# One signal of TensorE per step in three pipelined loops of a routed-expert kernel, with the transposes put ahead of the down product in two of them

## The chip, the cores and the metric

The kernel runs on one core of a Trainium2 chip. The metric is the time of one execution on the device in microseconds (us), the median of several runs.

## The reference

Four blocks follow each other, each with a residual and a layer norm, on 4 x 512 = 2048 tokens of width 128: a gated state-space mixer, a mixture of 64 experts (inner width 88, eight experts per token, and two shared experts), an attention with 16 heads of 8, and an MLP with weights of +1 and -1. The change lies in the second block:

```
logits = x @ gate_w.T
scores = jax.nn.sigmoid(logits)
...
rw = jnp.zeros((T, E), dtype=scores.dtype).at[jnp.arange(T)[:, None], topk_idx].add(topk_w)
...
def _mlp(x, gw, uw, dw):
    return jax.nn.silu(x @ gw.T) * (x @ uw.T) @ dw.T
...
expert_out = jax.vmap(lambda gw_, uw_, dw_: _mlp(x, gw_, uw_, dw_))(Wg, Wu, Wd)
routed = jnp.einsum('eth,te->th', expert_out, rw)
shared = _mlp(x, Sg, Su, Sd)
out = (routed + shared).reshape(B, S, H)
```

## The kernel before, in words

The tokens are 16 tiles of 128 rows. Each engine has its own instruction stream written out by hand, and semaphores are all that orders the streams against each other; there is no scheduler. TensorE is PE, VectorE DVE, ScalarE ACT, GpSimd POOL, and SP issues most DMAs.

The expert block has three parts on PE, one after the other.

**The dense tile** (`dense_expert`, lines 1510 to 1539): the first tile goes through all 64 experts, two at a time, in 32 pairs and 35 steps. In step i PE multiplies the tile with gate and up weights of pair i (G, L1526, one matmul of 352 columns), multiplies pair i-3 with its down weights (D, L1531), and transposes the gated rows of pair i-2 (T, L1538). ACT makes the silu of pair i (L701) and copies the transposed rows out of PSUM (`hmT`, L705); DVE multiplies silu, up half and routing weight (L998). DVE's part is interleaved with the routing of the second half of the tokens (`route(1)`, L1018 to L1108).

**The shared tiles** (`shared_expert`, lines 1541 to 1561): all 16 tiles go through the shared experts in 18 steps; in step t PE does G of tile t (L1546), T of tile t-1 (L1552) and D of tile t-2 (L1559). ACT does silu (L715) and the `hmT` copy (L718), DVE the product `hm` (L982), the addition into `xb` (L986), and after the steps 6, 8, 9 and 11 some work on the routing weights (L1117 to L1125).

**The expert loop** (`pe_pair`, `act_pair`, `dve_pair`): the rows routed to experts lie in DRAM in blocks of 128 rows of one expert. POOL scatters them there by indirect DMA (`xd`, L542, 120 calls), SP loads them back four blocks at a time (`xin`, a part of `big`; L390, L409) and stores the results (`ob`, a part of `big`, to `od`; L394), and POOL gathers the results per token (L558). Two blocks are a pair, one pair a step: steps 4 to 133. In step s PE does, in this order,

- D, the down products of pair s-6 (L1604), after waits for `th_copied` and for `acc_done` (ACT has emptied that PSUM bank of two steps before),
- T, the transposes of the gated rows of pair s-4 (L1612), after a wait for `hm_ready`,
- G, the gate and up products of pair s-2 (L1617), after a wait for `x_copied`,
- X, the transposes of the rows of pair s (L1627), after a wait for their load.

Each of the four signals a semaphore of its own (`d_ready`, `th_ready`, `gu_ready`, `xt_ready`). In a step ACT waits for D and copies it into `ob` (L731), waits for T and copies it into `hmT` (L737), waits for G and makes the silu (L741). DVE makes `hm` (L1148), copies X into `xbT` (L1152), and from step 80 on adds a gathered row (`add_row`, L1169) and in each second step does a part of the routing weights (`weights_of`).

Work of the next block is put beside the late steps. From step 112 on (`EARLY`) ACT clears a part of the attention's store in the steps 112 and 113 (`blank`, L769). In the steps 116, 118 and 120 PE does, between D and T, the transposes of the first sequence (x, L1661) and its query and key products (q, k, L1667), into the PSUM bank that D of the next step writes. It waits ahead of each for `acc_done` of the D of the step before, and ahead of the next step's D until ACT has copied the bank (x: L754, one copy; q and k: L762 and L763, two). In `act_pair` these copies (`beside(s)`) come right behind the copy of D. DVE splits q and k in the steps 120 and 122 (`qk_part`, L1182 to L1188). SP writes the parts to DRAM, loads the first stack of queries and keys, issues the store of the pairs 122 and 123 and then signals `stack_ready`, for which the attention scores that PE puts behind step 130 (L1712) wait.

The second half's results are gathered by POOL once all stores of the loop have landed.

Of the kernel before, what the change touches and what calls it, by code (L numbers as in the profile page):

```python
# [11 lines left out]
P = 128  # L12
# [20 lines left out]
def build(nc, x, layer_in, layer_state, w_out, b_out,  # L33
# [4 lines left out]
    NT = T // P  # L38
# [5 lines left out]
    I = I2 // 2  # L44
# [82 lines left out]
    with ExitStack() as ctx:  # L127
# [159 lines left out]
        xt_ready, x_copied, s_sh = sem("xt_ready"), sem("x_copied"), sem("s_sh")  # L287
        gu_ready, sg_ready, hm_ready = sem("gu_ready"), sem("sg_ready"), sem("hm_ready")
        th_ready, th_copied, d_ready, acc_done = sem("th_ready"), sem("th_copied"), sem("d_ready"), sem("acc_done")
        dg_ready, dsg_ready, dhm_ready = sem("dg_ready"), sem("dsg_ready"), sem("dhm_ready")  # L290
        dth_ready, dth_copied, dense_ready = sem("dth_ready"), sem("dth_copied"), sem("dense_ready")
# [51 lines left out]
        def _(sp):  # L343
# [44 lines left out]
            def quad_in(r, body, src, at):  # L388
                sp.wait_ge(xt_ready, body * 8 + (2 * r + 2))
                sp.dma_start(xin[:, r], src[:, bass.ds(at, 1)].rearrange("p a j m -> p (a j) m")).then_inc(ld[r], 16)  # L390
# [42 lines left out]
            sp.wait_ge(d_ready, NT + (BLOCKS[0] + untouched * TILES[1]) // 2)  # L433
# [6 lines left out]
            sp.wait_ge(d_ready, NT + NPAIR)  # L440
# [200 lines left out]
        def _(act):  # L641
# [49 lines left out]
            for i in range(E // 2 + 2):  # L691
                if i in ACT_BESIDE:
                    if ACT_BESIDE[i] == "scores":
                        scores(1)
                    else:
                        turned(B + ACT_BESIDE[i])
                if i < E // 2:
                    act.wait_ge(dg_ready, i + 1)
# [4 lines left out]
                if i >= 2:  # L703
                    act.wait_ge(dth_ready, i - 1)
# [7 lines left out]
            for t in range(NT + 2):  # L712
                if t < NT:
                    act.wait_ge(gu_ready, t + 1)
                    act.activation(sg[:, t % 2], ps[:, 2 + t % 2, 0:I2].rearrange("p (a i) -> p a i", a=2), ACT.Silu).then_inc(sg_ready, counted(t))  # L715
                if 1 <= t <= NT:
                    act.wait_ge(th_ready, t)
# [3 lines left out]
            def act_pair(s, u, earlier=0, beside=None):  # L721

                static = isinstance(s, int)
                if not static or DN + SKIP <= s:
# [4 lines left out]
                    act.wait_ge(d_ready, s + (NT - DN + 1))  # L730
# [4 lines left out]
                if not static or TH + SKIP <= s < NPAIR + TH:  # L735
                    act.wait_ge(th_ready, s + (NT - TH + 1))
                    act.activation(hmT[0:KI, (u - TH) % 2], ps[0:KI, 4 + (u - TH) % 2, 0:2 * P].rearrange("p (a i) -> p a i", a=2),  # L737
                                   ACT.Copy).then_inc(th_copied, 1)
                if not static or GU + SKIP <= s < NPAIR + GU:
                    act.wait_ge(gu_ready, s + (NT - GU + 1))  # L740
# [1232 lines left out]
```

## Time and profile before

| | us |
|---|---|
| median of three runs (651.83 to 659.26) | 653.27 |
| the profiled execution's own time | 656.46 |
| its span, first to last instruction | 654.7 |

A row of the timeline gives start, duration, engine, line, operation, tensors and count of merged instructions; in brackets the idle time before it and what ended it. A matmul's end is modelled. PE's records come in twice the number of float32 matmuls. A later matmul may start before the modelled end of the one before it; what counts for PE's pace is the distance from start to start. A row of the windows gives the stretch, its length, the busy us (count) of PE, PEld, DVE, ACT and POOL, the granted clock as a share of full speed, the DMA share and GB/s.

### The profile page before, as it was taken

Reading aid. Unit: us, or ns where it says so; the run is one execution under the profiler, and the core shown is the slowest. Engines: PE = TensorE matmul, PEld = TensorE weight load, DVE = VectorE, ACT = ScalarE, POOL = GpSimd, SP = SyncE. Lnnn points to the kernel's source line nnn. Section 1 sums busy time; section 2 is a strip of 40 time slices with the busy share of each in tenths; the row PEclk is TensorE's granted clock in tenths of the full one; section 3 lists DMA queues with packets and bytes.
Section 4 is the critical chain, followed back from the end, with each engine's and each line's share of the span. In section 5 each row is a group of like instructions: output and inputs, shape, how many; then the busy total and the mean of one; then the engine's idle time right before and its main releaser. Section 6 shows DMA issues by size and latency. Waiting matters only on the chain.

```text
span 654.7 us, 13130 instructions
## 1 busy us (share of the span) xinstructions
PE 588.2 (90%) x3712; PEld 367.2 (56%) x3713; DVE 483.6 (74%) x1238; ACT 400.3 (61%) x900; POOL 372.9 (57%) x401
## 2 busy tenths in 40 slices
PE   4958898999999999998859999798999999898994
PEld 2436666699999999997722232232232334344542
DVE  4887663666656667776897888698878886779886
ACT  3613544456666666676595778476677777866541
POOL 5107777777777377756357877877364000245552
PEclk9969899999999999999986999799999999999998
DMA  8999971277776788876552442153123100000001
GB/s 256 409 310 253 342 273 52 94 213 221 224 222 189 208 220 218 228 204 172 166 139 69 116 124 70 33 155 84 38 85 91 38 1 3 2 0 2 17 17 33
DMA packets 98716, 91.52 MB, mean 140 GB/s; under 512 B 9872, under 2 KB 83696, under 8 KB 97776
## 3 DMA queue, kind: packets, MB, share of 16 engines
q1 hardware_dynamic: 90704, 75.01, 38.5%
q0 software_dynamic: 7680, 15.74, 8.9%
q8 instruction: 21, 0.34, 0.2%
q10 hardware_dynamic: 288, 0.23, 0.2%
q14 instruction: 23, 0.19, 0.1%
HBM read 45.14 MB, written 45.61 MB: 139 GB/s over the span
## 4 chain that ended last, share of the span: by engine, by line
PE 61%; DVE 18%; POOL 10%; issue 5%; ACT 4%; DMA 2%; POOLq 0%; DVEq 0%; ACTq 0%
PE ps L1617 11%; PE ps L1604 8%; PE ps L1732 6%; PE ps L1722 6%; PE ps L1712 4%; PE ps L1612 4%; PE ps L1627 4%; DVE mx L1226 4%; POOL arena L558 3%; PE ps L1531 3%; PE ps L1526 3%; DVE arena L1344 2%; DVE xt L910 1%; PE ps L1546 1%; DVE arena L1336 1%
## 5 line engine op out<-in xcount | busy, mean ns | idle before, releaser
L1226 DVE TENSOR_REDUCE mx<-ps 128x2 f32<-128x1024 f32 x128 | 150.6, 1217 | 32.6 <-PE ps L1712 32.1
L803 ACT ACTIVATE big<-ps 128x512 f32<-128x512 f32 x256 | 141.3, 597 | 46.1 <-PE ps L1722 43.2
L542 POOL DMA_INDIRECT xd<-xt,idx x120 | 121.2, 1010 | 38.8 <-issue 35.8
L1617 PE MATMUL ps<-arena,xbT 128*128 x496 | 94.9, 314 | 0.0
L1722 PE MATMUL ps<-arena 128*128 128x512 bf16 (+1 forms) x256 | 87.8, 397 | 5.3 <-ACT big L803 4.4
L558 POOL DMA_INDIRECT big<-od,idx x72 | 71.4, 991 | 34.2 <-issue 19.9
L1148 DVE TENSOR_TENSOR hm<-sg,ps 128x176 f32<-128x176 f32 x124 | 41.8, 337 | 62.6 <-ACT sg L741 62.4
L1712 PE MATMUL ps<-arena 125*128 125x512 bf16 (+1 forms) x256 | 71.5, 393 | 10.0 <-DVE mx L1226 9.8
L1604 PE MATMUL ps<-arena,hmT 96*128 x496 | 77.0, 278 | 1.2 <-ACT hmT L737 1.1
L731 ACT ACTIVATE big<-ps 128x256 f32<-128x256 f32 x124 | 47.6, 384 | 47.6 <-PE ps L1604 47.1
L1617 PEld LDWEIGHTS ps<-arena,xbT 128*128 128x128 f32 x496 | 74.1, 190 | 0.9 <-issue 0.8
L1732 PE MATMUL ps<-big,keep 128*32 128x512 f32 x512 | 70.6, 624 | 0.0
L1722 PEld LDWEIGHTS ps<-arena 128*128 128x128 bf16 (+1 forms) x256 | 20.9, 98 | 86.9 <-issue 42.3
L1604 PEld LDWEIGHTS ps<-arena,hmT 96*128 96x128 f32 x496 | 65.2, 191 | 4.1 <-issue 2.5
L558 POOL DMA_INDIRECT arena<-od,idx x48 | 46.7, 974 | 30.7 <-DMA od<-big 14.6
L486 POOL TENSOR_SCALAR rstd<-mv 128x4 f32<-128x4 f32 x20 | 5.4, 271 | 97.3 <-DVE mv L903 97.2
L1794 PE MATMUL ps<-arena 128*128 128x512 bf16 x240 | 54.1, 379 | 2.3 <-DVE arena L1336 2.3
L741 ACT ACTIVATE sg<-ps 128x176 f32<-128x176 f32 x124 | 39.4, 318 | 21.6 <-PE ps L1617 17.2
L1152 DVE COPY xbT<-ps 128x256 f32<-128x256 f32 x124 | 51.8, 417 | 0.8 <-PE ps L1627 0.8
L1612 PE MATMUL ps<-idf,hm 128*96 128x128 f32 x248 | 47.7, 273 | 2.5 <-DVE hm L1148 2.5
L1712 PEld LDWEIGHTS ps<-arena 125*128 125x128 bf16 (+1 forms) x256 | 23.6, 100 | 46.8 <-DVE mx L1226 20.7
L1627 PE MATMUL ps<-idf,big 128*128 128x128 f32 x248 | 47.4, 273 | 0.9 <-issue 0.6
(222 smaller groups left out, 997.9 us busy)
## 6 DMA issues: line engine op xcount, KB each, us to landing
big<-xd SPq DMA_DIRECT2D x62, 256.0 KB
od<-big SPq DMA_DIRECT2D x62, 256.0 KB, 2.5
arena<-scr SPq DMA_DIRECT2D x96, 96.0 KB
xd<-zeros SPq DMA_DIRECT2D x1, 8192.0 KB, 29.5
xd<-zeros SPq DMA_DIRECT2D x1, 7680.0 KB, 29.7
arena<-w_gu SPq DMA_DIRECT2D x4, 1408.0 KB, 23.7
arena<-w_d SPq DMA_DIRECT2D x4, 768.0 KB, 19.3
scr<-places SPq DMA_DIRECT2D x8, 384.0 KB, 2.5
```

Of the source, the lines that this page charges most:

```text
L542: pool.indirect_dma_start(out=xd[f], out_offset=bass.IndirectOffsetOnAxis(ap=idx[:, t, k:k + 1], axis=0), in_=xt[:, t], in_offset=None).th ...
L558: pool.indirect_dma_start(out=slot[:, k], out_offset=None, in_=od[f], in_offset=bass.IndirectOffsetOnAxis(ap=idx[:, t, k:k + 1], axis=0)). ...
L803: act.activation(ering[:, HG * (mt % 2) + h], ps[:, 4 + h % 2, :], ACT.Exp, scale=SCALE).then_inc(exp_ready, 1)
L1226: v.tensor_reduce(mx[:, k, TB * h + 2 * a:TB * h + 2 * a + 2], ps[:, 2 * a:2 * a + 2, :], AX_X, ALU.max).then_inc(s1_free, 1)
L1604: ins = pe.matmul(ps[:, 6 + (u - DN) % 2, M * a:M * a + M], hmT[0:KI, (u - DN) % 2, a], wd_s[0:KI, bass.ds(expert(2 * (u - DN) + a), 1), : ...
L1612: ins = pe.transpose(ps[0:KI, 4 + (u - TH) % 2, P * a:P * a + P], hm[:, (u - TH) % 2, a], idf[:])
L1617: ins = pe.matmul(ps[:, 2 + (u - GU) % 2, I2 * a:I2 * a + I2], xbT[:, (u - GU) % 2, a], wgu_s[:, bass.ds(expert(2 * (u - GU) + a), 1), :]. ...
L1627: ins = pe.transpose(ps[:, u % 2, P * a:P * a + P], xin[:, quad, 2 * part + a], idf[:])
L1712: ins = pe.matmul(ps[:, c, :], flat(kst[0:KM, head(i, h), P * c:P * c + P]), flat(qst[0:KM, head(i, h), :]), start=True, stop=True)
L1722: pe.matmul(ps[:, 4 + h % 2, :], flat(qst[:, head(i, h), P * mt:P * mt + P]), flat(kst[:, head(i, h), :]), start=True, stop=True).then_inc ...
L1732: ins = pe.matmul(ps[32 * h:32 * h + 32, 6, :], vs[:, k, mt, h], ering[:, HG * (mt % 2) + h], start=(mt == 0), stop=(mt == TB - 1))
L1794: ins = pe.matmul(ps[:, n % FC, :], w, h1[b % 2][:, part, kk] if layer else xp[:, part, L * b:L * b + L], start=(kk == 0 and part == 0), s ...
```

## The change

Each step of the three parts signals once, on its last matmul that others wait for: `dense_step`, `tile_step` and `pair_step` take the place of ten semaphores. What waited for one of the four parts of a step now waits for that step's signal. In the dense tile and the shared tiles T is put ahead of D, and the signal comes behind T: D is signalled by the next step's. In the expert loop PE's order stays (D, T, G, X) and the signal sits on X. ACT waits once a step; in `act_pair` the order becomes `hmT`, silu, copy of D, `beside`. The remaining waits for `d_ready` on SP and ACT are renumbered.

```diff
@@ dense_expert
-                        pe.matmul(ps[:, 1 + i % 3, 0:2 * I2], xT[:, 0:P], wgu_s[:, 2 * i:2 * i + 2, :].rearrange("p e n -> p (e n)"),
-                                  start=True, stop=True).then_inc(dg_ready, 1)
+                        ins = pe.matmul(ps[:, 1 + i % 3, 0:2 * I2], xT[:, 0:P], wgu_s[:, 2 * i:2 * i + 2, :].rearrange("p e n -> p (e n)"),
+                                        start=True, stop=True)
+                    if 2 <= i < E // 2 + 2:
+                        pe.wait_ge(dhm_ready, i - 1)
+                        for a in range(2):
+                            ins = pe.transpose(ps[0:KI, 4 + 2 * (i % 2), P * a:P * a + P], dhm[:, (i - 2) % 3, a], idf[:])
+                    if i < E // 2 + 2:
+                        ins.then_inc(dense_step, 1)
                     if i >= 3:
                         pe.wait_ge(dth_copied, i - 2)
...
-                    if 2 <= i < E // 2 + 2:
-                        pe.wait_ge(dhm_ready, i - 1)
-                        for a in range(2):
-                            ins = pe.transpose(ps[0:KI, 4 + 2 * (i % 2), P * a:P * a + P], dhm[:, (i - 2) % 3, a], idf[:])
-                        ins.then_inc(dth_ready, 1)
@@ shared_expert
-                        ins.then_inc(th_ready, counted(t - 1))
+                    if t <= NT:
+                        ins.then_inc(tile_step, 1)
...
-                        ins.then_inc(d_ready, counted(t - 2))
+                        if t == NT + 1:
+                            ins.then_inc(tile_step, 1)
@@ DVE, shared tiles
-                    v.wait_ge(d_ready, t - 1)
+                    v.wait_ge(tile_step, min(t + 2, NT + 2))
@@ act_pair
+                if not static or GU + SKIP <= s:
+                    act.wait_ge(pair_step, s + 1)
+                if not static or TH + SKIP <= s < NPAIR + TH:
+                    act.activation(hmT[0:KI, (u - TH) % 2], ps[0:KI, 4 + (u - TH) % 2, 0:2 * P].rearrange("p (a i) -> p a i", a=2),
+                                   ACT.Copy).then_inc(th_copied, 1)
+                if not static or GU + SKIP <= s < NPAIR + GU:
+                    act.activation(sg[:, (u - GU) % 2], ps[:, 2 + (u - GU) % 2, 0:2 * I2].rearrange("p (a i) -> p a i", a=2)[:, :, 0:I],
+                                   ACT.Silu).then_inc(sg_ready, 1)
                 if not static or DN + SKIP <= s:
...
-                    act.wait_ge(d_ready, s + (NT - DN + 1))
                     act.activation(ob[:, quad, 2 * part:2 * part + 2], ps[:, 6 + (u - DN) % 2, 0:2 * M].rearrange("p (a m) -> p a m", a=2),
                                    ACT.Copy).then_inc(acc_done, 1)
                 if beside is not None:
                     beside(s)
@@ pe_pair
-                    ins.then_inc(d_ready, 1)
...
-                    ins.then_inc(th_ready, 1)
...
-                    ins.then_inc(gu_ready, 1)
...
-                    ins.then_inc(xt_ready, 1)
+                if not static or SKIP <= s:
+                    ins.then_inc(pair_step, 1)
```

On ACT, in the steps 116 to 118 of the expert loop, the order before is (`places` and `sc` are the two copies of q):

```order
L731 ACTIVATE big<-ps 128x256 [waits d_ready,stq3]
L754 ACTIVATE xT<-ps 128x512 [waits s_tr]
L737 ACTIVATE hmT<-ps 96x256 [waits th_ready]
L741 ACTIVATE sg<-ps 128x176 [waits gu_ready]
L731 ACTIVATE big<-ps 128x256 [waits d_ready]
L737 ACTIVATE hmT<-ps 96x256 [waits th_ready]
L741 ACTIVATE sg<-ps 128x176 [waits gu_ready]
L731 ACTIVATE big<-ps 128x256 [waits d_ready,stq0]
L762 ACTIVATE places<-ps,b_qk_s 128x512 [waits s_qk]
L763 ACTIVATE sc<-ps,b_qk_s 128x512
```

and now, in the same steps (`big` is `ob` here):

```order
L727 ACTIVATE hmT<-ps 96x256 [waits pair_step]
L730 ACTIVATE sg<-ps 128x176
L737 ACTIVATE big<-ps 128x256 [waits stq3]
L752 ACTIVATE xT<-ps 128x512 [waits s_tr]
L727 ACTIVATE hmT<-ps 96x256 [waits pair_step]
L730 ACTIVATE sg<-ps 128x176
L737 ACTIVATE big<-ps 128x256
L727 ACTIVATE hmT<-ps 96x256 [waits pair_step]
L730 ACTIVATE sg<-ps 128x176
L737 ACTIVATE big<-ps 128x256 [waits stq0]
L760 ACTIVATE places<-ps,b_qk_s 128x512 [waits s_qk]
L761 ACTIVATE sc<-ps,b_qk_s 128x512
```

The copies of x and q stood behind a wait for D alone; now they stand last in the step, behind the wait for the whole step and three other instructions.

On PE, two steps of the dense tile before (G, D, T):

```order
L1526 MATMUL ps<-arena,xT 128x352 [waits dhm_ready]
L1531 MATMUL ps<-arena,hmT 128x128 [waits dth_copied]
L1531 MATMUL ps<-arena,hmT 128x128
L1538 MATMUL ps<-idf,big 96x128 [waits dhm_ready]
L1538 MATMUL ps<-idf,big 96x128
L1526 MATMUL ps<-arena,xT 128x352 [waits dhm_ready]
```

and now (G, T, D):

```order
L1520 MATMUL ps<-arena,xT 128x352 [waits dhm_ready]
L1525 MATMUL ps<-idf,big 96x128 [waits dhm_ready]
L1525 MATMUL ps<-idf,big 96x128
L1531 MATMUL ps<-arena,hmT 128x128 [waits dth_copied]
L1531 MATMUL ps<-arena,hmT 128x128
L1520 MATMUL ps<-arena,xT 128x352 [waits dhm_ready]
```

The transposes moved past the down products and past the wait for `dth_copied`.

## Rows read from the trace of the kernel before

**Rows 1.** The page: the chain that ended last, share of the span by engine.

```profile
PE 61%; DVE 18%; POOL 10%; issue 5%; ACT 4%; DMA 2%; POOLq 0%; DVEq 0%; ACTq 0%
```

**Rows 2.** PE behind an idle stretch (timeline), and windows: busy us, granted clock, DMA.

```profile
71.00 1.22 PE L1531 MATMUL ps<-arena,hmT 96*128 96x128 f32 x4 [2.28 <-ACT hmT L705]
...
71.00:73.60 2.60, 2.60 (x8) 2.05 (x9) 2.50 (x13) 0.54 (x2) 1.92 (x3) 0.50 1.03 355
...
133.50:286.00 152.50, 152.31 (x1215) 149.68 (x1214) 100.41 (x283) 98.01 (x304) 111.75 (x108) 1.00 0.78 215
```

**Rows 3.** Timeline, one step of the expert loop: start us, duration us, instruction.

```profile
250.07 0.61 PE L1604 MATMUL ps<-arena,hmT 96*128 x4
...
250.52 0.38 PE L1612 MATMUL ps<-idf,hm 128*96 128x128 f32 x2
...
250.74 0.76 PE L1617 MATMUL ps<-arena,xbT 128*128 x4
...
251.34 0.38 PE L1627 MATMUL ps<-idf,big 128*128 128x128 f32 x2
...
251.56 0.61 PE L1604 MATMUL ps<-arena,hmT 96*128 x4
```

**Rows 4.** Timeline of POOL, the first gather of the second half.

```profile
332.15 0.98 POOL L558 DMA_INDIRECT arena<-od,idx  x1 [14.57 <-DMA od<-big]
```

**Rows 5.** Timeline of PE, steps 118 and 119: q, T, and the next step's D.

```profile
300.55 1.02 PE L1667 MATMUL ps<-xT,w_qkv_s 128*128 128x512 f32 x2
301.42 0.38 PE L1612 MATMUL ps<-idf,hm 128*96 128x128 f32 x2
...
303.14 0.71 PE L1604 MATMUL ps<-arena,hmT 96*128 x4 [0.53 <-ACT hmT L737]
```

**Rows 6.** Timeline of ACT, the copies of x and q.

```profile
297.67 0.60 ACT L754 ACTIVATE xT<-ps 128x512 f32<-128x512 f32 x1 [1.46 <-PE ps L1661]
...
301.62 0.69 ACT L762 ACTIVATE places<-ps,b_qk_s 128x512 bf16<-128x512 f32 x1 [0.42 <-PE ps L1667]
302.20 0.68 ACT L763 ACTIVATE sc<-ps,b_qk_s 128x512 f32<-128x512 f32 x1
```

**Rows 7.** Timeline of ACT where its instructions follow each other without a wait.

```profile
294.30 0.37 ACT L737 ACTIVATE hmT<-ps 96x256 f32<-96x256 f32 x1
294.56 0.31 ACT L741 ACTIVATE sg<-ps 128x176 f32<-128x176 f32 x1
294.76 0.39 ACT L731 ACTIVATE big<-ps 128x256 f32<-128x256 f32 x1
295.02 0.40 ACT L737 ACTIVATE hmT<-ps 96x256 f32<-96x256 f32 x1
```

**Rows 8.** Timeline, steps 120 to 125: DVE's first `hm`, a row addition, PE's T behind DVE.

```profile
308.15 0.34 DVE L1148 TENSOR_TENSOR hm<-sg,ps 128x176 f32<-128x176 f32 x1 [2.08 <-ACT sg L741]
...
311.37 1.70 DVE L1169 SCALAR_TENSOR_TENSOR tmp<-big,wk,tmp 128x128 f32<-128x128 f32 x1
...
317.57 0.42 PE L1612 MATMUL ps<-idf,hm 128*96 128x128 f32 x2 [1.65 <-DVE hm L1148]
```

**Rows 9.** Timeline of PE and SP, steps 129 and 130: first scores, store.

```profile
325.79 0.60 PE L1712 MATMUL ps<-arena 125*128 125x512 bf16 x2
...
324.88 0.40 SPq L394 DMA_DIRECT2D od<-big  x1
```

**Rows 10.** Timeline: end of the dense tile, a shared tile's DVE work, start of the loop.

```profile
104.47 0.71 PE L1531 MATMUL ps<-arena,hmT 96*128 96x128 f32 x4 [0.47 <-ACT hmT L705]
...
116.39 1.22 DVE L1117 SCALAR_TENSOR_TENSOR ra<-rb,sc 128x1024 f32<-128x1024 f32 x1
...
126.85 0.93 SPq L409 DMA_DIRECT2D big<-xd  x2
...
130.48 0.44 PE L1627 MATMUL ps<-idf,big 128*128 128x128 f32 x2 [0.38 <-DVE xb L986]
```

**Rows 11.** The page's DMA issues: KB each, median us from issue to landing.

```profile
od<-big SPq DMA_DIRECT2D x62, 256.0 KB, 2.5
```

More of the change, by code:

```diff
@@ L286, in build @@
         rows_back, comb, summed, s_wk = sem("rows_back"), sem("comb"), sem("summed"), sem("s_wk")
[L287 to L291, printed above, removed]
+        pair_step, x_copied, s_sh = sem("pair_step"), sem("x_copied"), sem("s_sh")
+        tile_step, sg_ready, hm_ready = sem("tile_step"), sem("sg_ready"), sem("hm_ready")
+        th_copied, acc_done = sem("th_copied"), sem("acc_done")
+        dense_step, dsg_ready, dhm_ready = sem("dense_step"), sem("dsg_ready"), sem("dhm_ready")
+        dth_copied, dense_ready = sem("dth_copied"), sem("dense_ready")
         s_pads, s_under = sem("s_pads"), sem("s_under")
@@ L432, in _ @@
                 write_parts(sp, 0, o)
-            sp.wait_ge(d_ready, NT + (BLOCKS[0] + untouched * TILES[1]) // 2)
+            sp.wait_ge(pair_step, DN + (BLOCKS[0] + untouched * TILES[1]) // 2)
             for o in range(2):
@@ L439, in _ @@
                 quad_out(r, sum(BODIES) - 1, oq[1], QUADS[1] - 4 + r)
-            sp.wait_ge(d_ready, NT + NPAIR)
+            sp.wait_ge(pair_step, DN + NPAIR)
             for o in range(2):
@@ L696, in _ @@
                         turned(B + ACT_BESIDE[i])
+                act.wait_ge(dense_step, i + 1)
                 if i < E // 2:
-                    act.wait_ge(dg_ready, i + 1)
                     if i >= 3:
@@ L734, in act_pair @@
                     beside(s)
[L735 to L740, printed above, removed]
-                    act.activation(sg[:, (u - GU) % 2], ps[:, 2 + (u - GU) % 2, 0:2 * I2].rearrange("p (a i) -> p a i", a=2)[:, :, 0:I],
-                                   ACT.Silu).then_inc(sg_ready, 1)
             for s0 in (0, 8):
@@ L775, in _ @@
             act.wait_ge(s_under, 1)
-            act.wait_ge(d_ready, NT + (BLOCKS[0] + untouched * TILES[1]) // 2)
+            act.wait_ge(pair_step, DN + (BLOCKS[0] + untouched * TILES[1]) // 2)
             def beside(s):
@@ L995, in dense @@
                 if i >= 3:
-                    v.wait_ge(dth_ready, i - 2)
+                    v.wait_ge(dense_step, i)
                 for a in range(2):
@@ L1150, in dve_pair @@
                 if not static or SKIP <= s < NPAIR:
-                    v.wait_ge(xt_ready, s + 1)
+                    v.wait_ge(pair_step, s + 1)
                     v.tensor_copy(xbT[:, u % 2], ps[:, u % 2, 0:2 * P].rearrange("p (a m) -> p a m", a=2)).then_inc(x_copied, 1)
@@ L1417, in _ @@
             pe.wait_ge(s_idf, 16)
-            pe.sem_inc(xt_ready, SKIP)
+            pe.sem_inc(pair_step, SKIP)
             def turn(k, src):
@@ L1505, in _ @@
                 to_y(c)
-            def counted(t):
-                return 1 + (SKIP if t == NT - 1 else 0)
             def dense_expert(beside):
@@ L1545, in shared_expert @@
                     if t < NT:
-                        pe.matmul(ps[:, 2 + t % 2, 0:2 * I2], xT[:, P * t:P * t + P], wsh_s[:], start=True, stop=True).then_inc(gu_ready, counted(t))
+                        ins = pe.matmul(ps[:, 2 + t % 2, 0:2 * I2], xT[:, P * t:P * t + P], wsh_s[:], start=True, stop=True)
                     if t == 1:
@@ L1597, in pe_pair @@
                 static = isinstance(s, int)
+                ins = None
                 if not static or DN + SKIP <= s:
```

7 lines of the change are left out of this document (3 added, 4 removed).

## The prediction

> **What bounds the kernel now.** I read the page's chain first: PE holds 61% of it [rows 1], and in the expert loop it is nearly all of it. The windows say why: from 133.5 to 286.0 us PE is busy 152.31 of 152.50 us at a granted clock of 1.00, the full level of 2.4 GHz [rows 2]. So I went to the timeline of one step. PE starts D, T, G, X at 250.07, 250.52, 250.74 and 251.34 and the next D at 251.56: distances of 0.45, 0.22, 0.60 and 0.22, a step of 1.485 us (as many us as over longer stretches), with no gap. ACT and DVE wait for it [rows 3]. Behind the loop POOL's gathers follow the last stores: it starts them at 332.15 after 14.57 us of idleness that a store ended [rows 4]. They hold up the attention, so what the loop's end loses goes through to the end of the kernel. The change has to be read as: where does PE, which never waited, now wait.
>
> **What signals cost.** Three of four signals of a step go, for 124 pairs. q's product has no signal inside it: its 1024 columns (two passes of 512) take 0.87 us from its start to that of T [rows 5], 0.85 ns a column. A step of the loop has 8 x 128 + 4 x 176 = 1728 columns and takes 1.485 us, 0.86 ns a column [rows 3]. Signals leave no trace in the pace, so I take 0. The other end: at the full level and two cycles a column 1728 columns are 1.44 us, so at most 0.045 us a step, 124 x 0.045 x 3/4 = 4.2 us, and some 0.5 in the first two parts.
> The Trainium skill, page "TensorE: Matmul & The Clock Gate", section "The cost: per-tile semaphore tail", speaks for the change: increments of matmuls that each signal serialize, at 26.3 ns each. As an estimate by that page, 3 x 124 x 0.0263 = 9.8 us would go. The trace does not agree, since the whole surplus of a step over 1.44 us is 45 ns for four signals.
>
> **The loop's ordinary steps.** Call E the moment at which X's modelled end lies, 0.16 us behind the next D's start (251.34 + 0.38 = 251.72 against 251.56); ACT starts 0.05 after such an end (q's copy at 301.62 against 300.55 + 1.02 = 301.57) [rows 3, 5, 6]. Now ACT does all three copies behind E: `hmT` at E + 0.05, silu 0.26 later, `ob` 0.20 later, 0.39 long [rows 7]: done at E + 0.90, seen by PE at some E + 0.95. D two steps on starts at E - 0.16 + 1.485 = E + 1.32, so 0.37 us are left. DVE's `hm` starts at E + 0.65 (silu's 0.31 and 0.03), with its own 0.34 done at 0.99 [rows 7, 8]; T two steps on comes at E - 0.16 + 1.485 + 0.45 = 1.78. It fits too. I cost these steps at 0; what hides it is that cover of 0.37 us.
>
> **The steps with x, q and k.** Here the cover is gone: PE waits within one step for copies that ACT now makes last. What is queued behind the waiting matmul is all of PE, and nothing else runs there.
> - x: its copy starts 0.26 behind that of `ob` (as 295.02 against 294.76 [rows 7]), at E + 0.51 + 0.26 = 0.77, and takes 0.60 [rows 6]; with 0.05 to reach PE that is 1.42. D wanted to start at E - 0.16: 1.6 us. Its transposes also wait for DVE's layer norm, which stands behind an `hm` that comes later by about 0.3 (ACT's clearing work is now behind the copies). Together 1.9.
> - q: ahead of it PE waits for `ob` of the step before. It gets there at E - 0.16 + 0.45 = E + 0.29 and the copy is seen at 0.95: 0.66 new. Behind it the two copies start 0.58 apart and the second takes 0.68 [rows 6]: 0.77 + 0.58 + 0.68 + 0.05 = E + 2.08 against E - 0.16, so 2.24. Before, D came 0.68 late (303.14 against T's start 301.42 + 0.22 + 0.60 + 0.22 = 302.46 [rows 3, 5]), so 1.56 more. 2.22 in all.
> - k repeats it: 2.14, as 0.08 of its first wait was there already.
> Sum 6.3 at step 121.
>
> **What comes back.** From step 120 DVE was the bound, with `hm`, row additions and the splitting of q and k: PE's T of step 125 waited 1.65 us, until 317.57. DVE's first `hm` there started at 308.15 after 2.08 us of waiting, because silu stood behind k's two copies; from it to that T are 9.42 us [rows 8]. Now silu comes ahead of k's copies, and DVE starts at E + 0.65 of step 120. T of step 120 lay at 306.15 (303.14, 1.49 for step 119, 0.45 and 0.87 for D and k, 0.2 for the restart and k's wait [rows 3, 5]), so E was 306.15 + 0.22 + 0.60 + 0.38 = 307.35; shifted by the 4.7 ahead of it (1.9, 2.22 and 0.58) it is 312.0, and `hm` comes at 312.7. The chain is 9.42 us at most; at least 1.3 less, since an addition at 311.37 took 1.70 us [rows 8] under POOL's arithmetic, which ends before the chain gets that far. I take 8.6, as two of its `hm` now wait for a step's end besides: T at 321.3 against 317.57. So 3.7 of the 6.3 remain (3.2 to 4.5).
>
> **The loop's tail.** The scores behind step 130 started at 325.79, when D and T allowed it, while SP's store of the pairs 122 and 123 was issued at 324.88 for 0.40 us ahead of `stack_ready` [rows 9]. That store waits for `ob` of step 129. D of step 130 started at 325.79 - 0.22 - 0.45 = 325.12, so step 129's last matmul ends at 325.28; `ob` is now done 0.90 later, 326.18, the issue at 326.6, and PE goes on at 326.7: +0.9 (0.5 to 1.2).
>
> **The first two parts.** In the dense tile T, ACT's copy and the next D form a ring of 1.40 us a step; PE waits 0.47 us for it three times even behind the last G (first row at 104.47 [rows 10]). With T ahead of D the ring opens: about 1.27 us a step where DVE's routing isn't the bound (the last 11 steps, 0.13 each, 1.4) and 1.8 at the end, 3.2 in sum. The shared tiles lose: silu now starts behind T, so `hm` of a tile needs a signal that itself needs `hm` of the tile before. T, silu, `hm` come to about 1.16 us, against PE's 1.27, which fits; but work of 1.22 us on DVE [rows 10] now lies in that ring, three times 1.0 and once 0.45, less 0.6 that PE waited already: 2.9, and 0.3 at the start. These cancel; with an addition that now stands behind the last signal I take +0.3. If the dense tile wins more, the loop can't use it: its first load is issued at 126.85, with half of 0.93 us for the issue [rows 10] and 2.5 us to land, as the stores of this size [rows 11], 129.8. The first X was at 130.48, so -0.7 is the floor; +2 is the other end.
>
> **The clock.** D behind q and k comes after some 2.1 us of idle PE. Before, 71.0 to 73.6 us ran at 0.50, the level of 1.2 GHz, behind an idle stretch of 2.28 us, and PE's 2.60 busy us there did the work of 1.30 [rows 2]. The 1.65 us at 317.57 [rows 8] had no such sequel. 2.1 is nearer the first. Two such places cost 0 to 2.6; part of k's is covered by DVE's chain, so I take 1.0.
>
> **The sum.** 3.7 + 0.9 + 0.3 + 1.0 + 0 = 5.9 us. The profiled execution took 656.46 us and would take 662.4; it was 3.2 above the median of 653.27, which would become 659.2. Less than 1% (6.5 us) can't be told from no change, and this stands just under it.
>
> **The rivals.**
> 1. Not slower: a signal does cost. The place is each of the 124 pairs; at the rows' bound 4.2 + 0.5 = 4.7 us come back, and with the loop starting 0.7 earlier instead of 0.3 later (1.0) the median stays at 653.5. It decides from 5.9/372 = 16 ns a signal. For it: four signals is the only difference of a step from a bare stream. Against it: the columns of q. By the page's 26.3 ns it would be 649.4. Chance 0.12.
> 2. The cover of 0.37 us in ordinary steps is not there, as ACT's waits for stores and its loop's own branches fall into it. 0.1 us in each of 100 steps is 10 us: 669. For it: ACT's margin is a quarter of a step. Against it: ACT's three copies take 0.9 of 1.485 us. Chance 0.13.
> 3. The change hardly acts there: DVE's chain from step 120 hangs on something other than silu (a gathered row), so 317.57 stays, and only 0.9 and 0.3 are left: 654.5. Against it: the row at 308.15 names silu. Chance 0.15.
> The forecast has 0.60, with a range of its own of 655.5 to 663.
>
> **How the numbers follow.** Slower by over 1% (above 659.8): 0.13 from rival 2 and nearly half of the forecast, 0.28, so 0.41. Faster by over 1% (below 646.7): only the upper end of rival 1 and what I have missed, 0.06. Within 1%: 0.53. The range takes in rivals 1 and 3 and half of 2: 652 to 667.
>
> **What would show it.** Right: a step from 140 to 280 us of 1.48 to 1.49; PE idle for some 1.4, then 0.5 and 2.1 twice (counted from modelled ends), around x, q and k, ended by ACT; the wait of 1.65 for `hm` at step 125 gone or below 0.9; 0.9 idle ahead of the first scores; in the dense tile 1.27 instead of 1.40. Wrong: a step below 1.47 (rival 1) or above 1.50 (rival 2), or a loop that ends less than 2 us or more than 8 us later, counted from its first X.

## The result, and the profile after

The changed kernel takes 675.39 us, median of 10 runs (673.70 to 678.51), the kernel before 654.28 on the same chip (10 runs): a ratio of 1.032, 95% interval 1.0285 to 1.0355. It is 21.1 us slower. The forecast was 659.2 us in a range of 652 to 667, so it was wrong. The profiled execution of the changed kernel has a span of 676.0 us, 21.3 more than before.

Read as before, the page's chain first. PE's share is about what it was [rows 1]; ACT has 5% for 4 and "issue" 6% for 5:

```profile
PE 59%; DVE 18%; POOL 9%; issue 6%; ACT 5%; DMA 3%; SPq 0%; POOLq 0%; DVEq 0%; ACTq 0%
```

The window over the expert loop (busy us and instructions of PE, its weight loads, DVE, ACT and POOL, then the granted clock, DMA share, GB/s) no longer shows a full PE. 9.45 us are idle where there were 0.19 [rows 2]. The clock is 1.00 as before.

```profile
133.50:302.00 168.50, 159.05 (x1251) 154.44 (x1251) 103.09 (x292) 88.31 (x309) 109.15 (x109) 1.00 0.72 198
```

What PE waited for from 134 to 312 us (us in total, times, longest):

```profile
PE ps L1602 <- ACT hmT L727: 8.9, 12, 0.9
PE ps L1602 <- ACT big L737: 1.2, 2, 0.9
PE ps L1657 <- DVE xt L908: 0.9, 1, 0.9
```

Twelve waits, not a hundred: the ordinary step is 1.48 to 1.49 us as before [rows 3]. They lie 12.9 us apart, at the start of each body of 8 steps. PE's timeline there:

```profile
249.92 0.76 PE L1613 MATMUL ps<-arena,xbT 128*128 x4
250.51 0.38 PE L1622 MATMUL ps<-idf,big 128*128 128x128 f32 x2
251.70 0.71 PE L1602 MATMUL ps<-arena,hmT 96*128 x4 [0.80 <-ACT hmT L727]
252.24 0.39 PE L1609 MATMUL ps<-idf,hm 128*96 128x128 f32 x2
252.46 0.61 PE L1613 MATMUL ps<-arena,xbT 128*128 x3
```

and such a place in the kernel before:

```profile
240.19 0.76 PE L1617 MATMUL ps<-arena,xbT 128*128 x4
240.78 0.38 PE L1627 MATMUL ps<-idf,big 128*128 128x128 f32 x2
241.07 0.71 PE L1604 MATMUL ps<-arena,hmT 96*128 x4
241.62 0.39 PE L1612 MATMUL ps<-idf,hm 128*96 128x128 f32 x2
241.84 0.61 PE L1617 MATMUL ps<-arena,xbT 128*128 x3
```

From G to G it is 2.54 us after and 1.65 before, 0.89 more. The name in the bracket misleads. ACT's copy that it names was not one that this D needs, and the row of the weight load of the same D says only "issue":

```profile
251.69 0.52 PEld L1602 LDWEIGHTS ps<-arena,hmT 96*128 96x128 f32 x4 [1.03 <-issue]
```

What stands there is `load_ids(-3, 3)`: PE's sequencer reads 12 expert numbers from `tab` into registers, behind the loop's branch and ahead of D. By its line (duration in ns min/median/max, first and last start), first after, then before:

```profile
L1632 PEldq TENSOR_LOAD <-tab x1: 1224/1224/1224, 250.1 to 250.1; - x1
```

```profile
L1636 PEldq TENSOR_LOAD <-tab x1: 847/847/847, 239.9 to 239.9; - x1
```

Two things differ. The load begins at 250.10, 0.42 us ahead of the last weight load of X; before, 0.93 ahead (239.85 and 240.79). And it takes 0.38 longer. 0.51 and 0.38 make the 0.89. The weight loads, two to a row for X, the last one begun at 250.52 after and at 240.79 before (first after, then before):

```profile
250.37 0.29 PEld L1622 LDWEIGHTS ps<-idf,big 128*128 128x128 f32 x2
```

```profile
240.64 0.29 PEld L1627 LDWEIGHTS ps<-idf,big 128*128 128x128 f32 x2
241.06 0.52 PEld L1604 LDWEIGHTS ps<-arena,hmT 96*128 96x128 f32 x4
```

In both kernels D's weight load begins 0.36 to 0.37 behind the end of the register load (251.32 and 251.69; 240.70 and 241.06).

```profile
L1598 PEldq EVENT_SEMAPHORE  x1: 51/51/51, 248.9 to 248.9; - x1
```

ACT's timeline shows by whom (`big` is `ob`, done at 248.82):

```profile
247.97 0.38 ACT L727 ACTIVATE hmT<-ps 96x256 f32<-96x256 f32 x1 [0.63 <-PE ps L1622]
248.25 0.30 ACT L730 ACTIVATE sg<-ps 128x176 f32<-128x176 f32 x1
248.44 0.38 ACT L737 ACTIVATE big<-ps 128x256 f32<-128x256 f32 x1
```

Before, the last to let it go was the wait for `xbT`, at 239.08, 1.00 ahead of the weight load of its G.

```profile
L1617 PEldq FUSED_REGOPS  x2: 51/51/51, 239.1 to 239.2; - x2
```

The Trainium skill, page "Perfetto Trace Analysis", section "Sequencer Loop", says that a sequencer pushes an engine's instructions into a queue and runs control instructions itself. These rows agree: the load runs on the sequencer from 250.10 to 251.32 while queued matmuls are worked off (X starts at 250.51), and is free only as far as the sequencer is ahead.

The steps with x, q and k, and the first scores (PE's timeline):

```profile
315.03 0.72 PE L1602 MATMUL ps<-arena,hmT 96*128 x4 [1.64 <-ACT xT L752]
317.73 1.12 PE L1663 MATMUL ps<-xT,w_qkv_s 128*128 128x512 f32 x2 [0.50 <-ACT big L737]
322.34 0.71 PE L1602 MATMUL ps<-arena,hmT 96*128 x4 [2.45 <-ACT sc L761]
325.03 1.13 PE L1663 MATMUL ps<-xT,w_qkv_s 128*128 128x512 f32 x2 [0.43 <-ACT big L737]
329.49 0.71 PE L1602 MATMUL ps<-arena,hmT 96*128 x4 [2.30 <-ACT sc L761]
343.46 0.71 PE L1602 MATMUL ps<-arena,hmT 96*128 x4 [1.06 <-ACT big L737]
350.26 0.61 PE L1708 MATMUL ps<-arena 125*128 125x512 bf16 x2 [3.20 <-SPq L340]
```

The bracket at 343.46 names the wrong one again. The `ob` that this D needs was copied by 341.81, and the weight load says "issue"; ahead of it stands a register load of 2.01 us:

```profile
L1632 PEldq TENSOR_LOAD <-tab x1: 2013/2013/2013, 341.2 to 341.2; - x1
```

```profile
343.45 0.52 PEld L1602 LDWEIGHTS ps<-arena,hmT 96*128 96x128 f32 x4 [1.29 <-issue]
```

Along the span: the loop's gate-up products begin 2.9 us later. From there to the one at 308.93 (before 294.30) 11.7 are added: 10.9 at 13 body starts and 0.8 in five other steps, three of them behind a load of 4 numbers that took 0.71 to 0.94. The six from there, around x, q and k, add 7.0 (21.3 for 14.3), the last eight give 0.65 back, and 3.5 come between the last G and the first scores. POOL's first gather behind the loop starts 25.9 later (358.03 for 332.15). By the second turn of x (474.37 before, 495.62 after) 4.6 of that are back; PE's waits in this stretch, most of them for DVE, sum to 11.7 for 15.7. I didn't follow them further.

### The profile page after: what moved, and what is told of

Same layout as the page of the kernel before. It is cut to its first block, busy times and chain, and to the rows that moved or that the text cites. A ratio compares the mean times of both kernels' runs of the same rounds, so it can differ in the third digit from the quotient of the medians.

```text
span 676.0 us, 13035 instructions
## 1 busy us (share of the span) xinstructions
PE 594.1 (88%) x3712; PEld 371.1 (55%) x3713; DVE 482.3 (71%) x1238; ACT 382.9 (57%) x900; POOL 367.7 (54%) x401
## 4 chain that ended last, share of the span: by engine, by line
PE 59%; DVE 18%; POOL 9%; issue 6%; ACT 5%; DMA 3%; SPq 0%; POOLq 0%; DVEq 0%; ACTq 0%
PE ps L1613 10%; PE ps L1602 8%; PE ps L1728 6%; PE ps L1718 6%; PE ps L1708 4%; PE ps L1622 4%; PE ps L1609 4%; DVE mx L1224 3%; POOL arena L558 3%; PE ps L1520 2%; PE ps L1531 2%; DVE arena L1342 2%; DVE xt L908 1%; DVE arena L1334 1%; DVE st L898 1%
## 5 line engine op out<-in xcount | busy, mean ns | idle before, releaser
L542 POOL DMA_INDIRECT xd<-xt,idx x120 | 117.6, 980 | 38.8 <-issue 36.1
L727 ACT ACTIVATE hmT<-ps 96x256 f32<-96x256 f32 x124 | 47.2, 380 | 105.4 <-PE ps L1622 99.3
L1602 PE MATMUL ps<-arena,hmT 96*128 x496 | 79.3, 283 | 17.5 <-ACT hmT L727 8.9
L1708 PE MATMUL ps<-arena 125*128 125x512 bf16 (+1 forms) x256 | 73.8, 404 | 12.0 <-DVE mx L1224 8.4
L1602 PEld LDWEIGHTS ps<-arena,hmT 96*128 96x128 f32 x496 | 66.8, 195 | 22.9 <-issue 22.3
L1728 PE MATMUL ps<-big,keep 128*32 128x512 f32 x512 | 69.1, 612 | 0.0
```

What stands on the lines that cost most here:

```text
L542: pool.indirect_dma_start(out=xd[f], out_offset=bass.IndirectOffsetOnAxis(ap=idx[:, t, k:k + 1], axis=0), in_=xt[:, t], in_offset=None).th ...
L1602: ins = pe.matmul(ps[:, 6 + (u - DN) % 2, M * a:M * a + M], hmT[0:KI, (u - DN) % 2, a], wd_s[0:KI, bass.ds(expert(2 * (u - DN) + a), 1), : ...
L1708: ins = pe.matmul(ps[:, c, :], flat(kst[0:KM, head(i, h), P * c:P * c + P]), flat(qst[0:KM, head(i, h), :]), start=True, stop=True)
L1728: ins = pe.matmul(ps[32 * h:32 * h + 32, 6, :], vs[:, k, mt, h], ering[:, HG * (mt % 2) + h], start=(mt == 0), stop=(mt == TB - 1))
```

## The experiments

Times are of whole kernels against the kernel before on the same chip. The other columns are medians over the body starts of the loop itself: "start" from G to G over it (an ordinary step is 1.485), "load" the duration of the first load there, "ahead" the time by which it began ahead of the last weight load of X. "Last 14" is the time of the last 14 distances from G to G, around x, q and k; in e1, e8 and e17, whose instructions there are those of the kernel before, it reads 30.9 to 31.0 for 30.2, so less than 1 us in it says nothing. All in us. The times come from several chips, on which the kernel before had medians of 652.4 to 654.6; the ratio compares on one chip.

| kernel | time | ratio (95%) | start | load | ahead | last 14 |
|---|---|---|---|---|---|---|
| before | 654.28 | 1 | 1.65 | 0.85 | 0.93 | 30.2 |
| after | 675.39 | 1.032 (1.0285 to 1.0355) | 2.54 | 1.22 | 0.42 | 36.6 |
| e1 loop as before | 653.99 | 1.0006 (0.9967 to 1.0046) | 1.62 | 0.85 | 0.96 | 31.0 |
| e2 loop only | 675.10 | 1.0326 (1.025 to 1.0403) | 2.49 | 1.17 | 0.42 | 36.2 |
| e3 D's signal, ob first | 666.89 | 1.0174 (1.0095 to 1.0252) | 2.14 | 0.85 | 0.45 | 35.0 |
| e4 after, 4 + 4 + 4 | 676.39 | 1.0351 (1.0273 to 1.0429) | 2.22, next 1.90 | 0.64 | 0.43 | 36.0 |
| e5 after, 4 for 12 | 669.64 | 1.0237 (1.016 to 1.0315) | 1.98 | 0.63 | 0.40 | 35.4 |
| e7 e3, sides early | 663.88 | 1.0136 (1.0058 to 1.0215) | 2.11 | 0.85 | 0.48 | 31.3 |
| e8 before, 8 signals | 655.86 | 1.0004 (0.996 to 1.0047) | 1.62 | 0.85 | 0.96 | 30.9 |
| e9 order alone | 665.31 | 1.0174 (1.0112 to 1.0236) | 2.04 | 1.18 | 0.88 | 34.1 |
| e10 before, 4 + 4 + 4 | 659.86 | 1.0072 (1.0039 to 1.0105) | 1.48, next 2.07 | 0.33 | 0.96 | 31.4 |
| e11 e7, xbT first | 655.42 | 1.0007 (0.9969 to 1.0046) | 1.78 | 0.85 | 0.80 | 31.4 |
| e12 before, a second load | 676.95 | 1.0338 (1.0275 to 1.0402) | 3.00 | 0.85 + 1.28 | 0.93 | 36.0 |
| e13 after, fetch +1 step | 675.88 | 1.0319 (1.0258 to 1.038) | 2.54 | 1.20 | 0.40 | 36.2 |
| e14 before, xbT first | 653.04 | 0.998 (0.9949 to 1.0012) | 1.53 | 0.85 | 1.05 | 31.4 |
| e15 after, xbT first | 674.89 | 1.0297 (1.0231 to 1.0363) | 2.48 | 1.15 | 0.39 | 37.0 |
| e16 after, fetch +2 steps | 674.50 | 1.0285 (1.0236 to 1.0335) | 2.55 | 1.22 | 0.40 | 36.1 |
| e17 before, fetch +1 step | 654.83 | 0.9991 (0.9955 to 1.0026) | 1.63 | 0.86 | 0.96 | 31.0 |
| e18 before, store later | 661.83 | 1.0098 (1.0064 to 1.0132) | 2.05 | 1.27 | 0.93 | 31.5 |

One line holds for every kernel with a single load at a start: start = 1.73 + load - ahead, within 0.02. After: 1.73 + 1.22 - 0.42 = 2.53; before: 1.73 + 0.85 - 0.93 = 1.65. Those are medians; of the single starts 189 of 199 keep to it within 0.03. The line says that D follows the end of the load by a fixed time, so the two causes, how late the load begins and how long it takes, add up.

**Which part of the change.** e1 has the new dense and shared tiles and the old expert loop (its semaphores start at NT + SKIP), e2 the reverse.

> Dense tile and shared tiles as changed, the expert loop with its four signals and its order of ACT as before. Theory A (the loss is in the expert loop, mostly at the start of each body of 8 steps): only the later start of the loop is left (first X at 133.13 after, 130.48 before: +2.65), so about 657 (655.5 to 658.5), and the distance of two gate-up products over a body's start is back at 1.65. Rival (the later end of the dense and shared tiles shifts everything behind it, transfers too): well above, 662 or more.

> Only the expert loop as changed, dense and shared tiles as before. Theory A: 21.1 less the 2.65 of the start, so about 673 (671 to 675), with 2.4 to 2.6 between two gate-up products over a body's start. Rival: 665 or less.

All of the loss is in the loop. The first two parts cost nothing that can be measured: the 2.65 us by which the first X came late in one profile are not in e1's time, and the first X lies 2.8 us apart in profiles of kernels that are alike up to there (130.03 in e9, 132.84 in e10).

**Who holds PE at a body's start.** e3:

```diff
+ act.wait_ge(down_done, s - (DN - 1))
+ act.activation(ob[...], ...).then_inc(acc_done, 1)
  act.wait_ge(pair_step, s + 1)
  act.activation(hmT[...], ...)
  act.activation(sg[...], ...)
- act.activation(ob[...], ...).then_inc(acc_done, 1)
```

> As changed, but the down product has a signal of its own again and ACT copies it first in the step (ob, hmT, silu); x and q copies still last. Theory A (PE's sequencer is held by the wait for ob's copy until 0.28 us before the down product, and so meets the register loads at a body's start too late): the wait is then ended by hmT's copy, 0.48 earlier, and each of some 13 body starts gives back about 0.5 of 0.87: about 669 (666 to 671), body starts at 1.9 to 2.2. Rival B (the row's own word: PE waits for hmT's copy there): hmT comes no earlier, so 675 to 677 and body starts at 2.5. Rival C (the copies of x, q, k alone): 675 to 677.

The numbers came as theory A had them (8.5 us less, starts at 2.14), and rival B falls, since hmT's copy comes no earlier there. But the gain came another way than I had said: the load begins hardly earlier (0.45 ahead for 0.42, now held by xbT's copy) and takes 0.85 again. Why is told below. The profile now names the wait rightly:

```profile
247.63 0.71 PE L1604 MATMUL ps<-arena,hmT 96*128 x4 [0.39 <-issue]
```

e4 and e5 go at the load itself. In e4 the second load stands ahead of the body's first G and the third behind it; in e5 both are gone:

```diff
- load_ids(-3, 3)
+ load_ids(-3)
...
+ load_ids(-1)
...
+ load_ids(-2)
```

> As changed, but of the 12 expert numbers that PE's sequencer loads at the start of a body only 4 are loaded ahead of the first down product (a load of 4 took 0.33 before), 4 ahead of the first gate-up product and 4 behind it. Theory A: 0.4 to 0.8 less at each of 13 body starts: 666 to 671. Rival B (PE waits for hmT's copy): no change, 675 to 677.

> As changed, but at the start of a body only 4 expert numbers are loaded, and stand for the other 8 too (8 of 16 pairs' experts are the wrong ones; no instruction of PE, ACT or DVE is left out). The kernel that split the 12 into three loads left the time as it was: 2.34 at a body's start and 1.78 in the step behind it, 0.64 over two ordinary steps more than with the load gone. Theory A, in its sharper form (every register load is paid, wherever it stands, since PE's sequencer has only 0.28 us in hand): 0.34 in place of 1.14 to 1.29 for the load, so 1.6 to 1.75 at a body's start and some 14 times 0.8 less, 665 (662 to 668). Rival B (PE waits there for ACT's copies, the loads lie beside it): no change, 674 to 677.

e4 missed. I had taken the later loads as hidden. They aren't: a body's start is at 2.22 and the step behind it at 1.90 (the text on record with e5 has 2.34 and 1.78, the same sum): 0.32 won at the one, 0.42 lost at the other. Nothing hides a load where the sequencer has no time in hand. e5 took 5.8 us off, less than expected because its load of 4 took 0.63 and not 0.34: 0.59 shorter, 0.56 less at each start. That the time follows the load's length speaks against rival B a second time.

**Doubling the load in the kernel before.** A first kernel that loaded the same 12 numbers twice was folded into one load by the compiler and says nothing (653.09 us, 0.9995); e12 loads 12 and then 16, both used.

> The kernel before, with the 12 numbers loaded twice at each body's start. Theory A: before, PE's sequencer had about 1.0 us in hand there, the start took 0.17 more than a step, so the cover is used up, and a second load of 0.85 is paid in full: 14 times 0.85, 664 to 667, body starts at 2.5. Rival B: the loads are hidden, 652 to 655.

> The kernel before, with a second load of 16 numbers at each body's start behind the one of 12, both used (a first try was folded into one load by the compiler and showed nothing). A load of 4 takes 0.33 and one of 12 takes 0.85, so one of 16 about 1.1. Theory A: before, PE's sequencer has about 1.0 us in hand at a body's start and spends all of it there (1.65 for 1.48), so the second load is paid in full: body starts at 2.7 to 2.8, and 14 times 1.1 more, 668 (665 to 671). Rival B: loads lie beside PE's work, 652 to 655.

676.95, 22 us more, above the 668 expected: the load of 16 took 1.28, not 1.1, each start grew by 1.35, and the static steps around x, q and k, with loads of their own, lost 5.8 too. PE's waits from 134 to 312 us in e12:

```profile
PE ps L1604 <- issue: 15.9, 13, 1.5
PE ps L1612 <- DVE hm L1148: 0.9, 1, 0.9
```

So the kernel before had used up its cover: every 0.1 us more on PE's sequencer at a body's start is 0.1 us of the kernel.

> The kernel before, with the 12 numbers loaded in three loads of 4, as in the run that split them in the changed kernel. Theory A: here the sequencer has about 1.0 us in hand, which hides a load of 0.33, and catches up between them: body starts at 1.48 to 1.55 in place of 1.65, so 1 to 2 less, 652; in the changed kernel, with 0.28 in hand, the same split gave nothing back (676.4). Rival (the split costs by itself, as it did in the step behind a body's start there, 0.3): 655 to 658.

Half right: the first load is hidden (1.48, where the same split in the changed kernel gave 2.31), but the two others, 0.33 and 0.63 long, meet the step behind it with nothing in hand and make 2.07 of 1.48. In sum 0.42 more than before, which is what three loads (1.30) take over one (0.85): the rival's 655 to 658 is nearer than my 652, and still too low.

**The place of the copies of x, q and k.**

```diff
  act.activation(ob[...], ...).then_inc(acc_done, 1)
+ if beside is not None: beside(s)
  act.wait_ge(pair_step, s + 1)
  ...
- if beside is not None: beside(s)
```

> The kernel with the down product's own signal, and ACT's copies of x, q, k right behind ob's as before, ahead of the wait for the whole step. From step 112 on the gate-up products took 36.6 us after, 35.0 with the down signal alone, 30.2 before. If the place of these copies is the cause of the rest: 31 to 32 there, and in all 3 to 4 less than the down signal alone: 663 (661 to 665). If it is not: 666 to 668.

31.3 us for the last 14, 3.7 less than in e3, as expected. The whole time is 3.0 lower too, but the two intervals overlap and don't show it.

**Order and signals apart.**

> The kernel before with its four signals, but ACT's instructions in the changed order (hmT, silu, ob, then the copies of x and q). Theory A: what counts is when ob's and xbT's copies are done against PE's sequencer. The silu then starts at the end of the gate-up products, 0.6 ahead of the end of the step, and ob's copy ends 0.5 to 0.6 earlier than in the changed kernel, so about 0.9 in hand: body starts at 1.65 to 1.9, and the loss of the order is small, 655 (653 to 658). If the order alone makes the loss: 665 or more.

The order alone costs 11 us, so my 655 was wrong and about half of the loss is not of the signals. The time in hand was worked out rightly (0.88 ahead for 0.93 before), but the load takes 1.18 here too. Another 3.9 us are in the last 14.

> The kernel before, with four more signals a step (eight for four): the first product or transpose of each pair raises a semaphore that nobody reads. If a signal costs PE nothing: 652 to 655. If it costs 0.026 each: 125 steps by four by 0.026 = 13, so 665 to 668.

Eight signals a step cost as much as four, within 3 us for 500 signals. By the 26.3 ns of the Trainium skill, page "TensorE: Matmul & The Clock Gate", section "The cost: per-tile semaphore tail", they would make 13 us here, as an estimate; the interval ends at 3, so this case doesn't agree.

**Who else holds the sequencer.** In both kernels DVE makes xbT ahead of hm:

```diff
- hm; xbT
+ xbT; hm
```

> The kernel with the down product's own signal and the early copies of x and q, and DVE's copy of the turned rows (xbT) ahead of the product hm. In its trace the sequencer is let go last by xbT's copy, 0.52 ahead of the gate-up product, and body starts are at 2.11. Theory A: with xbT 0.8 earlier the copies for the down product let it go last, 0.76 ahead, and body starts come to 1.85 to 1.9: 14 times 0.25 less than 663.9, 660.5 (659 to 662.5). Rival (hm 0.4 later holds the transposes): the same or slower, 663 to 668.

> The kernel before with DVE's xbT ahead of hm. Its sequencer was let go last by xbT's copy, 1.0 ahead of the gate-up product. If that is the bound at a body's start, xbT 0.6 to 0.8 earlier takes the 0.17 of each body's start away: 2 less, 652 (650.5 to 653.5). If the load itself and the branch bound it (1.4 us of the sequencer's own time): no change, 653 to 655.

> As changed, with DVE's xbT ahead of hm. With the down product's own signal this exchange brought 663.9 to 655.4. Theory A: in the changed kernel ob's copy lets the sequencer go last (0.28 ahead), not xbT's, so xbT's place is worth nothing at the body starts: 2.5 as before it, 673 to 677. Rival (xbT was the bound there as well): 668 or less.

With D's own signal the exchange takes the start from 2.11 to 1.78 (0.80 ahead for 0.48) and the time from 663.9 to 655.4; with the single signal it does nothing, since ob is the last there. So the 0.5 us in hand that were lost come back only with both, ob's copy and xbT's early. In the kernel before it takes 0.12 from each start. e14's 653.04 is the lowest median of the study, but its interval reaches to 1.0012, so no version here is shown to beat the kernel before. e11, with two signals a step for four, equals it.

**Why the load is longer.** SP fetches the next four rows (L390) and stores four rows of ob (L394) near it. The fetch as in e16 (+ 3 for + 4 in e13, and in e17 on xt_ready), then the store as in e18, in the kernel before and all bodies but the last:

```diff
- sp.wait_ge(pair_step, body * 8 + (2 * r + 2))
+ sp.wait_ge(pair_step, body * 8 + (2 * r + 4))
...
- sp.wait_ge(acc_done, body * 8 + (2 * r + 4))
+ sp.wait_ge(hm_ready, body * 8 + (2 * r + 6 + NT))
```

> As changed, but SP fetches each four rows one step (1.48 us) later. In the changed kernel and in the one with the order alone, the load of 12 numbers at a body's start stands 0.46 us behind the start of SP's issue of such a transfer and takes 1.14 to 1.29; in those where it took 0.85 it stands 1.4 us or more behind. Theory D (SP's issue makes the load longer): 0.85 again, body starts at 2.15 for 2.54, 13 times 0.38 less, 671 (669 to 673). Rival (the length comes of the order of ACT or of something else): loads at 1.14 or more, 675 to 678.

> As changed, but SP fetches each four rows two steps later. One step later hardly moved the issue near a body's start (it stands behind the store of ob, 0.65 after that), which still began 0.58 ahead of the load. Two steps later it waits for the end of the body's last step, behind the load's start. Theory D (SP's issue makes the load longer): 0.85 to 0.9, body starts at 2.15, 13 times 0.38 less, 671 (669 to 673). Rival (the length comes of something else): loads at 1.14 or more, 675 to 678.

> The kernel before, with SP's fetch of each four rows one step later: the issue that stood 1.45 ahead of the load at a body's start then stands 0.1 ahead of it. Theory D: the load takes 1.15 to 1.3 in place of 0.85 and the body's start 1.95 to 2.1 in place of 1.65, 5 more: 659 (657 to 661). Rival: 0.85 and 1.65 as before, 652 to 655.

> The kernel before, with SP's store of each four rows of results waiting for DVE's product hm of the same step in place of ob's copy: 1.1 us later. Moving the fetch neither cured the changed kernel (load at 1.10 to 1.37 with the fetch 2.16 ahead) nor hurt this one (0.85). What is left of SP: in all kernels so far the load of 12 was long when the store's issue began 0.8 to 1.4 ahead of it (69 of 69) and 0.85 when it began earlier (104 of 109). Here it then begins about 1.0 ahead. Theory E (the store's transfer makes the load longer): 1.15 to 1.25, body starts at 1.95 to 2.05, 659 (657 to 661). Rival (the store only stands where ob's copy puts it, and something else of the late ob makes the load long): 0.85, 1.65, 652 to 655.

e13 didn't move the issue (SP keeps its order, and the store ahead of it waits for ob), so it tells nothing. In e16 the loop's loads took 1.00 to 1.37 with the fetch 2.02 or more ahead, so a fetch near the load isn't needed for a long one. In e17 they took 0.84 to 0.86 with the fetch issued between 0.11 ahead and 0.18 behind; but what it moves comes later: it was issued at 239.71, the load ended at 240.54, and even from 241.0 to 241.5 the DMAs moved only 25 GB/s. So e17 clears the issue by SP and not the transfer. For fetches issued earlier, whose transfer by that delay of 1.3 us or more falls into the load, there are e14, with loads of 0.85 to 0.88 (issued 1.19 to 1.34 ahead), and one load of e17, at 303.33, with 0.84 (0.77 ahead, no store within 3.7). In e18 the store moved and with it the fetch behind it, to 0.19 to 0.69 ahead, where no run has a fetch without a near store. The load went from 0.85 to 1.27, the start from 1.65 to 2.05, the kernel up by 6.4 us. That a near store makes the load long is shown by e18, and six kernels agree, e16 among them without a near fetch. How it acts is open, and it has an exception: in e16's first full body the load at 145.09 took 0.86 with a store 0.82 ahead, where the changed kernel's took 1.40 with a store 0.78 and a fetch 0.13 ahead. The traffic alone isn't it: during that load of 0.86 the DMAs moved 303 GB/s, during the one of 1.22 at 250.10 247. SP's timeline and the load in e18:

```profile
231.83 0.38 SPq L397 DMA_DIRECT2D od<-big  x1
```

```profile
L1639 PEldq TENSOR_LOAD <-tab x1: 1154/1154/1154, 233.0 to 233.0; - x1
```

and SP in the kernel after, 1.11 ahead of the load at 250.10, and before, 2.10 ahead of the one at 239.85:

```profile
248.99 0.40 SPq L394 DMA_DIRECT2D od<-big  x1
249.65 0.38 SPq L390 DMA_DIRECT2D big<-xd  x1
```

```profile
237.75 0.40 SPq L394 DMA_DIRECT2D od<-big  x1
238.40 0.38 SPq L390 DMA_DIRECT2D big<-xd  x1
```

## Why the prediction was wrong

**The step that failed** is in the loop's ordinary steps: "I cost these steps at 0; what hides it is that cover of 0.37 us". Its times were right to 0.1 us: PE saw ob at 248.86, E + 0.95 as worked out, and nearly all ordinary steps kept 1.485. But the cover was measured against PE's matmuls. What waits is the sequencer, and at 13 body starts it has to run a load of 0.85 us, mostly with a branch ahead of it, out of that same time. The load now begins 0.42 instead of 0.93 ahead of the last weight load (0.5 us, which e3 and e11 together gave back but for 0.13), and the late ob moved SP's store next to the load (0.38, shown by e18 made, by e3 undone and by e9 without a change of signals). 11.7 us instead of 0. That the kernel before had starts of 1.65 for 1.49 in its trace was the sign that nothing was left there; I didn't look at distances over a body's start, nor at PE's sequencer rows. The same step fails once more behind k, at the last static body's start with its load of 2.01 us: 2.80 for 1.49, another 1.3. It comes back in every kernel with this loop (e2, e13, e15, e16: loads of 2.02 to 2.09).

The terms, to the first scores of the profile (us):

| term | forecast | measured |
|---|---|---|
| start of the loop | 0.3 | 2.9, of which e1 shows nothing in the time |
| body starts and other loop steps | 0 | 11.7 |
| x, q and k | 6.3 | 7.0 |
| what comes back | -2.6 | -3.6 |
| clock | 1.0 | 1.6 |
| last static body's start | 0 | 1.3 |
| ahead of the first scores | 0.9 | 3.5 |
| sum | 5.9 | 24.4; 21.3 at the end |

**x, q and k.** The mechanism and the waits came as forecast: 1.64, 0.50, 2.45, 0.43 and 2.30 us, for some 1.4, then 0.5 and 2.1 twice, and e7 gave 3.7 of the last 14 back. DVE's chain gave way as forecast (the wait of 1.65 us for `hm` is gone): the three steps that took 2.80, 3.60 and 2.26 before take 1.49, 1.99 and 1.58. So 3.4 remain for the 3.7 forecast. That the last eight distances give back only 0.65 comes of the clock and of the load of 2.01 us.

**The tail.** 0.9 forecast, 3.5 measured up to the scores: what came last was SP's signal for the loaded stack (L340), behind the writing of q's and k's parts, and not ob's store alone. This term was mis-sized, and why the writing came late I didn't test. Part of it came back in the attention.

**The first two parts.** The dense step is 1.26 us for the 1.27 forecast, the shared tiles wait for `hm` as expected (three times 0.85), and the sum near 0 is borne out by e1.

**The clock.** 1.0 forecast. Behind the wait of 2.45 us the granted clock stayed at 1.00; behind the one of 2.30 us it was 1.00 to 330.98 and then fell to 0.50, the level of 1.2 GHz, to 334.39 (columns as above):

```profile
322.30:324.60 2.30, 2.26 (x16) 2.03 (x16) 0.00 (x0) 0.48 (x3) 1.23 (x2) 1.00 0.16 41
...
329.40:331.40 2.00, 1.91 (x14) 1.91 (x15) 1.79 (x3) 0.00 (x0) 1.84 (x3) 0.89 0.00 0
...
331.00:334.40 3.40, 3.40 (x17) 3.31 (x15) 1.79 (x5) 0.97 (x4) 0.57 (x1) 0.50 0.29 82
```

The two steps there took 2.18 and 2.44 for 1.48 and 1.51, 1.6 more. The size is near the forecast, and that is partly luck. In e2, e13 and e16, with the same instructions there, the clock fell one wait earlier and the last 14 differ by 0.5 at most; and it fell in e1, e8 and e17 as well, whose last 14 are 0.7 to 0.8 above the kernel before's, in whose profile it didn't fall there.

**Signals** at 0: right, within e8's 3 us. Rival 1 falls with it. Rival 2 had the time nearest (669) and the missing cover, but not the place: it is PE's sequencer that has nothing in hand and not ACT, and the loss is at body starts and not in each step. Rival 3 falls by the rows of x, q and k.

## What to carry to other kernels

Some of TensorE's waits are instructions of its sequencer (here the one for `acc_done`, and those on the row that works out an address from a register) and hold all that is behind them. What the sequencer must do at a loop's start, branch and register loads, is paid out of the time by which the last such wait is met early. So compare a body's start with an ordinary step before judging a cover, and look at the queue rows of the engine (PEldq), not only at its busy rows. A wait that the profile puts down to a copy while the weight load says "issue" may be the sequencer's own, as at 251.70 and 343.46; look for a register load ahead of it. Fewer signals are worth nothing here that the runs can tell; what they make late, ob's copy and with it a store, is what costs.

## What the runs showed of the hardware

A register load of PE's sequencer from SBUF took 0.33 us for 4 numbers and 0.85 for 12 when undisturbed. With a 256 KB store issued by SP 0.84 to 1.27 us ahead of it, a load of 12 took 0.15 to 0.6 longer. From 150 to 305 us of the traces up to e17 this holds for all 72 such loads at body starts (after, e2, e9, e13, e15, e16: 1.00 to 1.46 us); of the 124 whose store was issued 1.84 or more ahead, 118 took 0.87 or less and none over 1.04; and e18 made it so in the kernel before. The one exception is e16's load at 145.09, 0.86 us with a store 0.82 ahead. That it is the store's reading of SBUF that holds the load up is a guess that no run tests; the amount of traffic doesn't tell long loads from short ones. Some loads of 4 were longer as well (0.4 to 0.9), and those of 2.0 to 2.1 us at the last static body's start, with SP writing the parts of q and k next to them, I didn't trace further.
